# An audio tower in one kernel: the first attention stage's TensorE transposes become ordinary products with the identity

**Trace summary.** How to read it: one execution, slowest core, us unless ns; L and a number is a source line. 1 busy time by engine, 2 the same in 40 slices (tenths; PEclk the granted TensorE clock), 3 DMA queues, 4 the chain that set the end, 5 groups by cost and what they waited for, 6 DMA issues and landing times.

```text
span 3205.9 us, 39324 instructions
## 1 busy us (share of the span) xinstructions
PE 2746.6 (86%) x8208; PEld 1341.6 (42%) x8208; DVE 2635.4 (82%) x3741; ACT 2054.8 (64%) x3806; POOL 2000.9 (62%) x918
## 2 busy tenths in 40 slices
PE   4788667999999999999999999999999986999785
PEld 2566432444444443444444444444444432454353
DVE  2655567999999999999999999999999995444355
ACT  2555356777767777777777777767777764555323
POOL 0000006888888888888888888888888894011121
PEclk8877678999999999999999999999999998787697
DMA  9000012333333333333333333333333332000012
GB/s 276 14 0 0 0 40 70 82 82 87 89 88 82 88 81 84 92 92 80 89 79 100 79 90 84 77 89 89 93 78 87 82 85 104 20 7 7 10 41 66
DMA packets 128813, 231.24 MB, mean 72 GB/s; under 512 B 18199, under 2 KB 118764, under 8 KB 128127
## 3 DMA queue, kind: packets, MB, share of 16 engines
q10 hardware_dynamic: 105600, 180.95, 22.4%
q1 hardware_dynamic: 20402, 45.56, 4.6%
q0 software_dynamic: 2752, 4.04, 0.4%
HBM read 201.53 MB, written 29.46 MB: 72 GB/s over the span
## 4 chain that ended last, share of the span: by engine, by line
PE 35%; DVE 28%; issue 21%; ACT 11%; DVEq 1%; DMA 1%; ACTq 1%; POOL 0%; SPq 0%; POOLq 0%
DVE arena L2086 12%; DVE ps L2072 6%; PE ps L961 6%; DVE arena L2079 6%; PE ps L917 4%; ACT arena L1460 2%; PE ps L1118 2%; PE ps L925 2%; PE ps L933 2%; PE ps L952 2%; ACT L1392 2%; PE ps L1189 1%; PE ps L988 1%; PE ps L806 1%; PE ps L798 1%
## 5 line engine op out<-in xcount | busy, mean ns | idle before, releaser
L1740 POOL TENSOR_TENSOR arena<-arena 128x968 f32<-128x968 f32 x640 | 1582.0, 2497 | 160.8 <-DVE arena L2086 154.7
L2086 DVE TENSOR_TENSOR_SCAN arena<-arena,ps 128x484 f32<-128x484 f32 x1120 | 1236.3, 1145 | 0.0
L961 PE MATMUL ps<-arena,ident 128*128 128x484 f32 x2560 | 1137.7, 570 | 0.8 <-POOL arena L1740 0.8
L1460 ACT ACTIVATE arena<-arena,nega 128x480 f32<-128x480 f32 x1280 | 811.9, 685 | 207.3 <-DVE arena L2086 174.8
L2072 DVE TENSOR_TENSOR ps<-arena,ps 128x484 f32<-128x484 f32 x1120 | 682.2, 656 | 44.8 <-PE ps L952 41.5
L961 PEld LDWEIGHTS ps<-arena,ident 128*128 128x128 f32 x2560 | 482.7, 190 | 484.9 <-issue 465.1
L917 PE MATMUL ps<-arena,wk 128*128 128x484 f32 x640 | 290.4, 576 | 5.8 <-ACT arena L1383 5.8
L952 PE MATMUL ps<-arena,sel 128*128 128x484 bf16 x560 | 207.6, 371 | 82.2 <-DVE ps L2072 81.9
L1699 POOL PARTITION_ALL_REDUCE arena<-arena x1 | 0.4, 380 | 393.5 <-DVE arena L2006 393.5
L1764 POOL DMA_INDIRECT s_rows<-arena x32 | 34.3, 1072 | 299.0 <-DVE arena L2259 291.7
L2079 DVE TENSOR_TENSOR_SCAN arena<-arena 128x968 f32<-128x968 f32 x80 | 186.6, 2333 | 0.0
(11 more groups left out here) (333 smaller groups left out, 3868.7 us busy)
## 6 DMA issues: line engine op xcount, KB each, us to landing
arena<-bc_rows ACTq DMA_DIRECT2D x720, 242.0 KB, 3.2
s_rows<-xs SPq DMA_DIRECT2D x1, 17424.0 KB, 49.2
arena<-w_dram SPq DMA_DIRECT2D x2, 2048.0 KB, 10.1
wp<-layers_dram SPq DMA_DIRECT2D x5, 518.0 KB, 3.7
wk_rows<-arena SPq DMA_DIRECT2D x10, 256.0 KB, 2.0
wk<-wk_rows SPq DMA_DIRECT2D x5, 512.0 KB, 4.3
arena<-moe_rows_dram SPq DMA_DIRECT2D x1, 2560.0 KB, 18.0
arena<-s_rows SPq DMA_DIRECT2D x38, 66.0 KB, 1.8
```

The costliest lines, as they stand in the source:

```text
L961: mm = nc.tensor.matmul(bank(Y + i), ident[:], gq[:, n % DB, i, :], start=False, stop=(n == STATES - 1), skip_group_check=True)
L1460: a = nc.scalar.activation(dA[:, n % DB, i, :].rearrange("p (b t) -> p b t", b=GB)[:, :, 1:T], dt[:, par, i, :].rearrange("p (b t) -> p b ...
L1740: nc.gpsimd.tensor_tensor(gq[:, n % DB, :, :], hs[:, n % DB, :, :], cb[:, n % DB:n % DB + 1, :].to_broadcast([P, 2, N]), ALU.mult)\
L2086: nc.vector.tensor_tensor_scan(hs[:, n % DB, i, :], dA[:, n % DB, i, :], bank(DBP + i), 0.0, ALU.mult, ALU.add).then_inc(s_h.sem, 1)
```

**Starting point.**

| | before |
|---|---|
| median of three runs | 3201.9 us (3188.87 to 3210.15) |
| the profiled execution | 3208.18 us, its span 3205.9 us |
| TensorE busy (products / weight loads) | 2746.6 / 1341.6 us |
| VectorE, ScalarE, GpSimd busy | 2635.4, 2054.8, 2000.9 us |
| line 779, line 814, line 826, products | 96, 96 and 32 |
| mean granted clock of the profiled execution | 0.926 |

**Computes.**

```python
q = _lin(x, wq_cr, bq_cr); k = _lin(x_down, wk_cr, bk_cr); v = _lin(x_down, wv_cr, bv_cr)
a = softmax(einsum('btc,bsc->bts', q, k) * scale)
out_cross = _ln(einsum('bts,bsc->btc', a, v), ln_cr_g, ln_cr_b)
# out_dot: the same with keys and values of x; out_cos: with q and k normalised
fused = concatenate([out_cross, out_dot, out_cos], axis=-1)
gate = softmax(einsum('btc,gc->btg', fused, gw) + gb)
z = gate[..., 0:1] * out_cross + gate[..., 1:2] * out_dot + gate[..., 2:3] * out_cos
```

**Patch.** The three places call the ordinary product instead of the transpose. The operands, their order, the destination and the waits stay.

```diff
@@ pe_gate_transposed
-                    mm = nc.tensor.transpose(ps[:, (5, 7)[b % 2], T * i:T * i + T], ao[:, b, i, :],
-                                             ident[0:T, 0:T])
+                    mm = nc.tensor.matmul(ps[:, (5, 7)[b % 2], T * i:T * i + T], ao[:, b, i, :],
+                                          ident[0:T, 0:T], start=True, stop=True)
@@ pe_outputs
-                        mm = nc.tensor.transpose(ps[0:KEYS[i], b, T * i:T * i + T], prob[:, b, lo:hi],
-                                                 ident[0:T, 0:T])
+                        mm = nc.tensor.matmul(ps[0:KEYS[i], b, T * i:T * i + T], prob[:, b, lo:hi],
+                                              ident[0:T, 0:T], start=True, stop=True)
@@ pe_mix
-                    mm = nc.tensor.transpose(ps[:, GATE_B, T * b:T * b + T], z[:, b, :], ident[0:T, 0:T])
+                    mm = nc.tensor.matmul(ps[:, GATE_B, T * b:T * b + T], z[:, b, :], ident[0:T, 0:T],
+                                          start=True, stop=True)
```

**Predicted.** TensorE was taken to set the attention stage's pace. A 20 us clock gain minus 5 us direct cost, reduced for doubt whether the clock follows in every step, gave 13 us off: 3189 us, range 3164 to 3212 us.

**After the run.** The edit saved 0.61% of the run time.

The changed kernel took 3183.1 us (median; 3171.4 to 3196.5) against 3202.6 us for the kernel before, measured beside it: a ratio of 0.9939, with a 95% interval of 0.9916 to 0.9962. The medians differ by 19.5 us.

The account below looks back on a forecast made before the run.

Parts of the forecast that it names:

- The worth of a step without the second fall: Attention stage: five later-form steps lose some 4 us each by running the output end and next projections at full speed, 20 us.
- the direct cost: All three places: 224 products in place of transposes add at most 0.038 us each, 8.5 us; taken as 5 us.
- the way in which the clock was to be kept: Output part, 231 to 241 us: ordinary products replacing line 814's transposes let the clock rise as elsewhere; part of the 20 us.
- TensorE sets the pace of the stage: Attention stage: the chain of waits runs almost wholly through TensorE's products, 41.2 us a step, so transpose cost and clock count.
- the clock might not follow: Attention stage: every step takes the later form and products are dearer, 17 us more, 3219 us; no separate chance given.

**Why the prediction was right, and where its reasons were not.**

The main cause of the measured gain: TensorE's granted clock no longer falls from 2.4 to 1.2 GHz a second time in each step of the attention stage. A float32 product with the identity takes about twice a transpose's time, and this added work lies partly inside two waits of TensorE, for the probabilities and before the next projections. Before, these waits lasted 2.3 to 2.6 and 2.38 us at the full clock, and the clock fell at or just behind one of them in each of six profiled steps; changed, they lasted 0.86 to 1.56 and 1.06 to 1.20 us, and it fell at neither. The six steps went from 236.4 to 218.6 us. That filling the waits is enough is shown by a kernel that kept every transpose and only added, in each of the two waits, nine transposes of the identity whose result nobody reads: no second fall, 212.9 us for the six steps, and 0.9873 (0.9825 to 0.9921) of the time before, where the change itself gave 0.9939 (0.9916 to 0.9962). In the change the gate's products, which lie in neither wait, have a part as well: with the gate's transposes put back the waits for the probabilities lasted 1.52 to 1.76 us at the full clock, and the clock fell again in three of six steps.

- **That the time would be 3189 us, 13 us less.** 3183.1 us was measured, 19.5 us less, inside the range. The worth of a step without the second fall was about right; the direct cost was put far too low, and the way in which the clock was to be kept was wrong. That the sum still came within 6 us is partly luck.
- **That TensorE sets the pace of the stage, so that its clock counts.** Right. In a step that before had its second fall at the probabilities, the outputs to the next projections took 12.25 us, and after the change 8.66 us; the projections to the gate went from 13.51 to 11.33 us. Before, the first ran wholly and the second partly at 1.2 GHz.
- **That a product costs at most 0.038 us more than a transpose, 5 us in all.** Wrong. The prediction divided the time of the output products by the six instructions that the profile counts, but these are three products of two instructions each. At the full clock three transposes take 0.41 us from start to start, and the three products in their place 0.86 us: 0.15 us more each, by which 224 of them would add some 34 us of engine time (an estimate). Only a part is paid: the gate grew by 1.19 us a step, while much of the rest fell into the waits. With products in the gate and the mix alone the six steps got 10 us shorter, but other stretches of the stage got as much longer, and the kernel took 1.0006 (0.9980 to 1.0032) of the time before.
- **That products in place of the transposes let the clock rise inside the output part.** Wrong. With products for the probabilities alone the clock fell in one step just behind the wait, and it stayed at 0.50 from 189 to 202 us although ordinary products alone filled the first 8 us of that; it came back in the wide projections. With the mix's transposes as products too it stayed at 0.50 from 193 to 210 us, without a single transpose there. The same was seen with products for the third and fourth sequence of a group alone. The gain comes from a fall that does not happen. Nor does it take the ordinary product: with every transpose issued twice and no product in its place, the kernel took 0.9958 (0.9935 to 0.9981) of the time before, and its last four profiled steps 35.3 to 36.3 us.
- **That five steps with the second fall at the probabilities lose some 4 us each, 20 us in all.** The size was right: the six profiled steps held four of them, which lost 4.0 to 5.3 us each, 18.3 us together, with the products' cost already paid. The other two, with the fall at the projections, together grew by 0.5 us.
- **That the clock might not follow and the time be 3219 us.** It did not come.

The prediction read a clock held down by transposes from a stretch in which they stood among products. The Trainium skill says something like it: "TensorE: Matmul & The Clock Gate", Part 4 (PE-mode transpose), says that the full clock does not engage for transposes, which do not count as busy in the same way. For holding the clock the traces disagree: transposes alone, added in the waits, kept the granted clock at 1.00 behind both of them. Whether transposes alone would raise it from 0.50 no run here shows.

What stays open: what makes the clock fall at one wait and not at another. The length of a wait alone does not decide it. With products for gate and mix alone, six waits of 2.4 to 2.7 us for the probabilities passed, while a fall followed each of the waits of 1.8 to 1.9 us behind them. With products for the probabilities alone, waits of 1.67 us before the projections passed twice and had a fall behind them once. Whether the moment of a wait counts was not tested apart from its length. Open too is how the gate's products take part, and why the late attention stage, which was not touched, was 13.7 us shorter in the profiled execution.

**What to carry to other kernels.**

Where TensorE sets the pace and its clock falls at short waits, look at each fall in windows of a microsecond and ask what the engine did before it; work put inside the wait can cost next to nothing and keep the clock for the dense part behind it. Before a gain is put down to an operation, try the same busy time in another form: here doubled transposes gave a gain without the operation, and so did unread transposes in the waits alone, the clearer test of the two. Check how many instructions of the profile make one operation before dividing by their count.

**What the runs showed of the hardware that was not expected.**

A float32 transpose is one instruction and the same product with the identity is two: 0.137 and 0.29 us each from start to start at the full clock, 121 columns. The output part, products of 121 to 128 columns and two of 484, did not regain the full clock after any of the falls seen at the probabilities, though TensorE was busy in it without a gap for up to 11 us (230.70 to 241.80 us in the kernel before); where projections followed, most of them 484 columns wide, it came back in them each time. Width alone does not explain it: the scores, 61 columns wide, had it back before their end in the changed kernel, within 4 us of their start (142.4 to 146.2 us).

The clock can fall where no pause is long: in every one of the six steps of all eight kernels it fell in the gate, in the pause behind it or within 1.1 us of that pause's end, and there no pause was longer than 1.58 us, while six waits of 2.4 to 2.7 us for the probabilities passed in one of these kernels.
